# Attention and a routed feed-forward layer on one core: the drain as one sequence per engine, the tile table by one-hot tables, 63 tiles with a buffer each

**Trace summary.** One profiled execution on the slowest core, in us unless ns is written; L12 is line 12 of the kernel. 1 busy time (PEld: TensorE's weight loads), 2 busy tenths in 40 slices (PEclk: granted clock), 3 DMA queues, 4 the chain that ended last, 5 costly groups with the idle time before them and its releaser, 6 DMA issues.

```text
span 264.3 us, 6213 instructions
## 1 busy us (share of the span) xinstructions
PE 221.1 (84%) x1773; PEld 186.6 (71%) x1774; DVE 177.7 (67%) x689; ACT 161.8 (61%) x610; POOL 145.3 (55%) x180
## 2 busy tenths in 40 slices
PE   7929999999999999999778578969989998996000
PEld 7718788888888888888566467848879987994000
DVE  1784778988888889889994375534545554563086
ACT  2363899888888898888841235644666675664000
POOL 2399000455566655555456547775776776777200
PEclk9986999999999999999955589997999999999655
DMA  7802498222222211501016214433343443311395
GB/s 217 231 0 53 120 368 258 56 80 74 82 82 80 81 45 54 156 23 34 30 50 158 55 54 182 109 104 90 84 121 86 102 117 82 89 50 55 113 380 170
DMA packets 32014, 28.91 MB, mean 109 GB/s; under 512 B 4208, under 2 KB 29424, under 8 KB 31600
## 3 DMA queue, kind: packets, MB, share of 16 engines
q1 hardware_dynamic: 24816, 17.12, 23.6%
q0 software_dynamic: 3728, 8.46, 9.5%
q10 hardware_dynamic: 3440, 2.97, 3.5%
HBM read 17.97 MB, written 10.57 MB: 108 GB/s over the span
## 4 chain that ended last, share of the span: by engine, by line
PE 71%; DVE 14%; DMA 4%; issue 4%; ACT 3%; POOL 1%; DVEq 1%; SPq 1%; POOLq 0%; ACTq 0%
PE s_ps L1109 8%; PE s_ps L1176 7%; PE oT_ps L1187 6%; PE o_ps L1216 6%; PE q_ps L1068 5%; PE k_ps L1068 4%; PE v_ps L1083 4%; PE q_ps L1116 4%; PE k_ps L1116 4%; DVE x L1051 4%; PE s_ps L1138 4%; PE k_ps L1090 3%; PE q_ps L1090 2%; PE v_ps L1121 2%; PE oT_ps L1121 2%
## 5 line engine op out<-in xcount | busy, mean ns | idle before, releaser
L517 POOL DMA_INDIRECT lists<-xrow,slot x48 | 54.5, 1136 | 43.9 <-DVE xrow L745 33.7
L573 POOL DMA_INDIRECT results<-yg,xt x64 | 61.3, 958 | 23.6 <-issue 16.2
L600 ACT ACTIVATE prob<-s_ps,nmax 128x128 f32<-128x128 f32 x128 | 45.4, 372 | 15.1 <-DVE nmax L721 15.1
L614 ACT ACTIVATE yg<-y_sb,xt 128x128 f32<-128x128 f32 x48 | 19.3, 402 | 20.8 <-DVE y_sb L771 20.4
L1109 PE MATMUL s_ps<-w_sb,hidT 128*128 x192 | 29.7, 277 | 1.5 <-ACT hidT L617 1.5
L771 DVE TENSOR_TENSOR y_sb<-s_ps,b_sb 128x128 f32<-128x128 f32 x48 | 14.0, 292 | 22.3 <-PE s_ps L1109 22.1
L717 DVE TENSOR_REDUCE smax<-s_ps 128x4 f32<-128x512 f32 x32 | 22.3, 696 | 9.4 <-PE s_ps L1176 9.4
L600 ACT ACTIVATION_READ_ACCUMULATOR prob<-s_ps,nmax 128x1 f32 x128 | 26.8, 209 | 0.0
L1109 PEld LDWEIGHTS s_ps<-w_sb,hidT 128*128 128x128 f32 x192 | 25.2, 191 | 2.2 <-issue 2.2
L998 DVE TENSOR_TENSOR prob<-prob,rsum 128x512 f32<-128x512 f32 x32 | 23.6, 738 | 1.1
L533 POOL TENSOR_TENSOR rstd<-ve,neg_half 128x1 f32<-128x1 f32 x16 | 9.2, 574 | 21.2 <-DVE ve L970 20.9
(11 more groups left out here) (178 smaller groups left out, 536.4 us busy)
## 6 DMA issues: line engine op xcount, KB each, us to landing
xt<-lists SPq DMA_DIRECT2D x64, 65.0 KB, 1.9
w_sb<-in_L_ffn_W SPq DMA_DIRECT2D x32, 128.0 KB, 2.6
b_sb<-in_L_ffn_b SPq DMA_DIRECT2D x1, 2048.0 KB, 8.3
prod_sb<-results SPq DMA_DIRECT2D x4, 384.0 KB, 6.6
prod_sb<-results ACTq DMA_DIRECT2D x4, 384.0 KB, 7.6
lists<-filling ACTq DMA_DIRECT2D x1, 1040.0 KB, 11.0
b_sb<-in_L_ffn_b SPq DMA_DIRECT2D x1, 1024.0 KB, 12.1
results<-yg,xt POOLq DMA_INDIRECT x64, 2.2
```

The lines of the kernel that those rows point to most:

```text
L517: pool.indirect_dma_start(lists, bass.IndirectOffsetOnAxis(ap=slot[b % 2][:, k:k + 1], axis=0), xrow[b % ROWS][:, k, :], None).then_inc(li ...
L573: pool.indirect_dma_start(results, bass.IndirectOffsetOnAxis(ap=xt[j][:, DEST:DEST + 1].bitcast(I32), axis=0), yg[j][:, :], None).then_inc ...
L600: last = nc.scalar.activation(prob[p][:, g, c, :], s_ps[g][:, c, :], ACT.Exp, bias=nmax[p][:, g, c:c + 1], scale=SCALE, accum_out=psum_row ...
```

**Old kernel.**

| | before |
|---|---|
| time, median of 3 runs | 266.42 us |
| profiled execution: its own time, and its span | 266.11 us, 264.3 us |
| mean granted TensorE clock | 0.907 |
| PE busy | 221.1 us, 84% |
| DVE busy | 177.7 us, 67% |
| ACT busy | 161.8 us, 61% |
| POOL busy | 145.3 us, 55% |
| chain of waits, by engine | PE 71%, DVE 14%, DMA 4%, issue 4%, ACT 3% |

**Task.**

```python
x = x + xattn(layernorm(x), ctx)       # q, k, v, softmax over 128 keys, out, @ Wo + bo
h = layernorm(x)
raw_gate = softmax(h @ gate)           # 16 experts
mask = one_hot(top_k(raw_gate, 3)).sum
g = mask * raw_gate;  g = g / max(sum(abs(g)), 1e-12)
hidden = relu(einsum('btd,edh->bteh', h, W1) + b1)
expert_out = einsum('bteh,ehd->bted', hidden, W2) + b2
x = x + einsum('bte,bted->btd', g, expert_out)
```

**Change tried.** Every engine's program is written out from the end of the 16th pipeline step on: the work of the last batches and of the tiles stands in one fixed order per engine, with no drain steps and no loop. There are 63 tiles (the exact bound) where there were 64, and each has a buffer of its own in SBUF, laid over the buffers of the attention that are free by then. The table entries are loaded into registers four at a time on TensorE and VectorE, 16 at a time on the load queue. The order of the tiles changes: a tile is placed by its number within its expert's list and then by expert. Its place is computed with minima against constants and a sum, turned into a one-hot row, and multiplied on TensorE into the table. The constants are made on GpSimd in step 2 and on VectorE in steps 5 to 8. GpSimd scatters the first two tiles before it writes the last batch's list. The PSUM buffers of a tile's stages are single for the first 6, 6 and 10 tiles and double after that.

```diff
@@ -45,15 +45,16 @@
     LAG1, LAG2 = 1, 4
     TILES_MIN = ROUTED // P
     TILES_MAX = (ROUTED + E * (P - 1)) // P
-    UNROLL = 16
-    TILES = -(-TILES_MAX // UNROLL) * UNROLL
-    TURNS = TILES // UNROLL - 1
-
-    EARLY = UNROLL
+    TILES = TILES_MAX
+
+    EARLY = 16
     SURE = 11
+    REST = TILES - EARLY
...
+        TWO_XT, TWO_HT, TWO_Y = 6, 6, 10
+
+        def xT_ps(s):
+            return s_ps[1][:, 0, :] if s < TWO_XT or s % 2 else t_ps[:, 0:P]
+
+        def hT_ps(s):
+            return oT_ps[:, 0:HS, :] if s < TWO_HT or s % 2 else v_ps[:, 0:H].rearrange("p (c n) -> p c n", c=HS)
+
+        def y_ps(s):
+            return s_ps[0][:, 0, :] if s < TWO_Y or s % 2 else o_ps[:, 0:D]
+
+        def last_user(two_from, s):
+            if s < two_from:
+                return s - 1
+            if s % 2:
+                return s - 2 if s - 2 >= two_from else two_from - 1
+            return s - 2 if s - 2 >= two_from else -1
 
         x_in = [sem(f"x_in{g}") for g in range(NG)]
...
+        def load_rows(eng, rows, lane, first, count, most):
+
+            n = min(count, TILES - first)
+            _, got = nc.values_load_multi_w_load_instructions(
+                table[0:1, lane, first:first + n], engines=[eng.engine], min_val=0, max_val=most,
                 skip_runtime_bounds_check_because="VectorE bounds the table's entries")
-            return row
-
-        def draining(i):
...
@@ -445,25 +436,30 @@
 
             pipeline(step)
 
-            sp.wait_ge(table_a_ready, 2)
+            def load_tile(s):
+                sp.dma_start(xt[s][:, :], lists[bass.ds(rows[s], P), :]).then_inc(xt_in[s % BUFS], 16)
+
+            rows = [None] * TILES
+            sp.wait_ge(table_a_ready, 1)
             for r in range(ROWS):
                 sp.wait_ge(listed[r], 16 * TOP_K * len(range(r, SURE, ROWS)))
-            row_a = early_row(sp, 0, SPARE - P)
-            for s in range(EARLY):
-                sp.dma_start(xt[s][:, :], lists[bass.ds(row_a[s + LAG2], P), :]).then_inc(xt_in[s], 16)
+            load_rows(sp, rows, 0, 0, EARLY, SPARE - P)
+            for s in range(EARLY - 1):
+                load_tile(s)
+            sp.wait_ge(t_v, B)
+            load_tile(EARLY - 1)
 
             for r in range(ROWS):
                 sp.wait_ge(listed[r], 16 * TOP_K * len(range(r, B, ROWS)))
             sp.wait_ge(filled_in, 16)
             sp.wait_ge(spare_in, 16)
-            sp.wait_ge(table_ready, 2)
-
-            def tile_step(s, j, row):
-
-                sp.wait_ge(y_out[j], PER * (s - j))
-                sp.dma_start(xt[j][:, :], lists[bass.ds(row(0), P), :]).then_inc(xt_in[j], 16)
-
-            tiles(tile_step, 0, sp, 0, SPARE + (IDLE - 1) * P)
+            sp.wait_ge(table_ready, 1)
+            for s in range(EARLY, TILES):
+                if s % BUFS == 0:
+                    load_rows(sp, rows, 0, s, BUFS, SPARE + (IDLE - 1) * P)
+
+                sp.wait_ge(xt_in[s % BUFS], 16 * (s // BUFS))
+                load_tile(s)
             load_products(sp, 0)
...
+            def scatter(s):
+                j = s % BUFS
                 pool.wait_ge(yg_ready, s + 1)
-                pool.indirect_dma_start(results, bass.IndirectOffsetOnAxis(ap=xt[j][:, DEST:DEST + 1].bitcast(I32), axis=0),
+                pool.indirect_dma_start(results, bass.IndirectOffsetOnAxis(ap=xt[s][:, DEST:DEST + 1].bitcast(I32), axis=0),
                                         yg[j][:, :], None).then_inc(y_out[j], 16)
+
+            dests(B - 4)
+            row_is_whole(B - 4)
+            list_k(B - 4, 0)
+            rstd_of(B - 2)
+            list_k(B - 4, 1)
+            list_k(B - 4, 2)
+            dests(B - 3)
+            row_is_whole(B - 3)
+            list_k(B - 3, 0)
+            rstd_of(B - 1)
+            list_k(B - 3, 1)
+            list_k(B - 3, 2)
+            dests(B - 2)
+            lists_of(B - 2)
+            dests(B - 1)
+            scatter(0)
+            scatter(1)
+            pool.wait_ge(fill_at_ready, 1)
+            pool.indirect_dma_start(lists, bass.IndirectOffsetOnAxis(ap=fill_at[:, :], axis=0),
+                                    filling[:, 0:PART, :].rearrange("p r c -> p (r c)"), None).then_inc(filled_in, 16)
+            lists_of(B - 1)
+            for s in range(2, TILES):
+                scatter(s)
 
...
+            def bias_rows(s):
+
+                load_rows(dve, rows, 1, s, GROUP, E - 1)
+
+            def tile_step(s):
+                if is_tile(s) and s % GROUP == 0:
+                    bias_rows(s)
                 if is_tile(s - LAG2):
-                    k = (j - LAG2) % 2
-                    dve.wait_ge(m_y, s - LAG2 + 1)
-                    if was_tile(s - LAG2 - 2):
-                        dve.wait_ge(yg_ready, s - LAG2 - 1)
-                    nc.vector.tensor_tensor(y_sb[k][:, :], y_ps[k], b2_sb[:, bass.ds(expert(LAG2), 1), :].rearrange("p a d -> p (a d)"),
+                    k = s - LAG2
+                    dve.wait_ge(m_y, k + 1)
+                    if k >= 2:
+                        dve.wait_ge(yg_ready, k - 1)
+                    nc.vector.tensor_tensor(y_sb[k % 2][:, :], y_ps(k),
+                                            b2_sb[:, bass.ds(rows[k], 1), :].rearrange("p a d -> p (a d)"),
                                             ALU.add).then_inc(y_ready, 1)
                 if is_tile(s - LAG1):
-                    k = (j - LAG1) % 2
-                    dve.wait_ge(m_h, s)
-                    nc.vector.tensor_tensor(hid[k][:, :], h_ps[k], b1_sb[:, bass.ds(expert(LAG1), 1), :].rearrange("p a h -> p (a h)"),
-                                            ALU.add).then_inc(hid_ready, 1)
...
+            def full_before():
                 dve.wait_ge(full_step, 3)
-                nc.vector.tensor_tensor_scan(full_ends[:, :], ones_f[:, :], full_f[:, :], 0.0, ALU.mult, ALU.add).then_inc(full_step, 1)
-
-            def pass_full_tiles():
+                dve.wait_ge(pair_step, 6)
+                nc.vector.tensor_tensor(full_older[:, :, :], older[:, 0:4, 0:E],
+                                        full_f[:, None, :].to_broadcast([P, 4, E]), ALU.min).then_inc(full_step, 1)
+
+            def full_places():
                 dve.wait_ge(full_step, 4)
-                nc.vector.tensor_scalar(full_passed[:, :], full_ends[:, :], tile_f[:, :], None, ALU.is_le).then_inc(full_step, 1)
-
-            def start_full_tiles():
+                nc.vector.tensor_reduce(full_at.rearrange("p c z -> p (c z)"), full_older[:, :, :], AX_X, ALU.add).then_inc(full_step, 1)
+
+            def full_are_valid():
                 dve.wait_ge(full_step, 5)
-                nc.vector.tensor_tensor(full_starts[:, :], full_passed[:, :], full_ends[:, :], ALU.mult).then_inc(full_step, 1)
-                nc.vector.tensor_reduce(full_expert[:, :], full_passed[:, :], AX_X, ALU.add).then_inc(full_step, 1)
-
-            def largest_start():
+                nc.vector.tensor_tensor(full_valid[:, :], full_at[:, :, 1], full_at[:, :, 0], ALU.subtract).then_inc(full_step, 1)
+
+            def full_hots():
                 dve.wait_ge(full_step, 6)
-                nc.vector.tensor_reduce(full_start[:, :], full_starts[:, :], AX_X, ALU.max).then_inc(full_step, 1)
-
-            def full_offset():
-                dve.wait_ge(full_step, 8)
-                nc.vector.tensor_scalar(full_off[:, :], full_start[:, :], -float(P), tile_row[:, :], ALU.mult,
-                                        ALU.add).then_inc(full_step, 1)
-
-            def full_entries():
-                dve.wait_ge(full_step, 9)
-                nc.vector.scalar_tensor_tensor(out=full_entry[:, 0:1], in0=full_expert[:, :], scalar=float(REGION),
-                                               in1=full_off[:, :], op0=ALU.mult, op1=ALU.add).then_inc(full_entry_ready, 1)
-                nc.vector.tensor_scalar(full_entry[:, 1:2], full_expert[:, :], float(E - 1), None, ALU.min).then_inc(full_entry_ready, 1)
+                for c in range(2):
+                    nc.vector.tensor_scalar(full_hot[:, c, :], step_f[:, 0:EARLY], full_at[:, c, 0:1], full_valid[:, c:c + 1],
+                                            ALU.is_equal, ALU.mult).then_inc(full_hot_ready, 1)
+
+            def full_are_early():
+                dve.wait_ge(full_hot_ready, 2)
+                nc.vector.tensor_reduce(full_early[:, :], full_hot.rearrange("p c t -> p (c t)"), AX_X, ALU.add).then_inc(full_step, 1)
+
+            def own_are_early():
+                dve.wait_ge(full_step, 7)
+                nc.vector.tensor_scalar(own_early[:, :], own[:, :], full_early[:, :], None, ALU.mult).then_inc(own_ready, 1)
 
             def table_of_full():
                 dve.wait_ge(t_tab_a, 1)
-                dve.wait_ge(table_a_ready, 1)
-                nc.vector.tensor_copy(table_a[0:1, :, LAG2:LAG2 + EARLY],
-                                      v_ps[0:1, 0:2 * EARLY].rearrange("p (a t) -> p a t", a=2)).then_inc(table_a_ready, 1)
-
```

(224 more changed lines are left out.)

612 lines of the change are left out of this document (267 added, 345 removed).

**Outcome.** Run time went down by 3.7%.

The changed kernel takes 256.48 us (median of four runs, 255.57 to 257.87) where the kernel before takes 266.33 us (four runs, 266.2 to 267.15). The ratio is 0.9628, with a 95% interval of 0.9574 to 0.9683, which is faster. The profiled execution has a span of 255.4 us against 264.3.

The account below looks back on a forecast made before the run. It took GpSimd's scatters, one every 1.26 us, as the bound nearly everywhere after the change. From 266.4 us it took 7.3 for the earlier last scatter and added 0.8 of losses: 259.9 us, range 256 to 263.5 us.

Parts of the forecast that it names:

- two engines are nearly tied in the tile stage: Tile stage: GpSimd issues one scatter every 1.26 us, TensorE runs at 1.21 us a tile in the loop.
- GpSimd becomes the bound nearly everywhere: Tile stage: without refill (4.7 us too much), loop-turn stops and one tile, TensorE ends well earlier, leaving GpSimd as bound.
- GpSimd's last scatter set the end before: Tile stage before: 64 scatters start over 83.7 us, only 4.1 us of it waiting; the last, at 245.48 us, sets the end.
- two scatters ahead of the last lists leave 60 steps behind the fill, not 63: GpSimd after the fill: 5.07 us to the next scatter, then 60 gaps of 1.26 us without waiting; last scatter at 238.2 us.
- the fill comes 0.6 us later and the drain otherwise takes the same time: Drain: two scatters fall partly into GpSimd's 2.88 us wait, delaying the fill 0.6 us to 157.3 us; otherwise its time is unchanged.
- the wait of the norm for VectorE: Drain before: last batch's norm waited from 145.15 to 149.23 us; the fill time was still taken as unchanged.
- 0.8 us is lost to small operations and to TensorE falling behind: Pipeline and tile stage: about 0.8 us lost to added small operations and TensorE falling behind 1.26 us a tile during register loads.
- The sum: Whole kernel: 266.4 us less 7.3 us from the earlier last scatter, plus 0.8 us of losses, gives 259.9 us.
- register loads every four tiles might stop TensorE for a microsecond each: Later 47 tiles: stops cost 12 us and last counts come 3 us late, giving 270 us; chance of slower 0.04.

**Why the prediction was right in its direction, and what it missed.**

**The main cause of the measured gain** is that TensorE's tiles, which held up the end before, now come 17.1 us earlier (its last output matmuls start at 225.82 us, not 242.91), so that GpSimd's row of indirect DMAs no longer waits and sets the end itself. GpSimd issues one every 1.26 us (0.96 us and 0.30 of issue). Before the change it waited 9.1 us in all between the last batch's norm and the last scatter, 5.0 of them in the drain and 4.1 among the scatters; now it waits 0.3. With one scatter fewer (1.3 us) and a norm 1.05 us later in the profiled run that makes the 9.0 us by which the last scatter comes earlier. That this row sets the end now, and did not before, is shown by leaving 24 of the later scatters out: the kernel after then starts its last scatter 9.7 us sooner after the norm (8.5 us for the same tile), the kernel before 0.5 us sooner.

- **That two engines are nearly tied in the tile stage, and that GpSimd becomes the bound nearly everywhere.** This held. TensorE's last output came 17.1 us earlier, and the kernel won only 9. With the refill between tiles 15 and 16 put back, which made TensorE's last output 1.5 us later after the norm, the kernel took 256.45 us, and the last scatter started 90.76 us after the norm where it was 90.83.
- **That GpSimd's last scatter set the end before.** Only in part. The end followed the last scatter, but GpSimd's row could not end before TensorE's last four tiles, which left the loop late; relieving GpSimd alone brought 0.5 us. So the 4.1 us of waiting among the scatters could be won only on TensorE's side.
- **That two scatters ahead of the last lists leave 60 steps behind the fill, not 63.** The count from fill to last scatter was exact (80.86 us, 80.9 predicted; the sum reckons a gap at 1.264 us where it says 1.26), but the two scatters saved nothing by themselves. Put back behind the lists they left the last scatter at 236.28 us (236.46 with them ahead); put ahead in the kernel before they brought nothing, ratio 1.0033 (1.0 to 1.0066). Their two steps were paid in another place, between the norm and the fill, where GpSimd had no wait left for them to fall into.
- **That the fill comes 0.6 us later and the drain otherwise takes the same time.** This is the term that failed: predicted 157.3 us, measured 155.60. Its place was known at 151.76 us, 4.5 us sooner than before. The prediction named the wait of the norm for VectorE (4.1 us) and did not count its end as a gain. It is now 0.3 us, and from the norm's use to the fill's place it takes 5.25 us where it took 7.06, with TensorE at its upper clock level (granted clock 1.00) from 145 us on, where it was 0.56 up to 155. Nearly all of the 5.0 us that GpSimd waited in the drain was won.
- **That 0.8 us is lost to small operations and to TensorE falling behind.** TensorE never held the row up, so that part was nothing. The norm of the batch third from the end started at 129.40 us where it was 129.19: 0.2 us for all the added small operations up to there. The last norm came 1.05 us later in the profiled run, and that loss is already in the fill's 155.60.
- **The sum** was 6.5 us, the medians say 9.85. 1.7 us of the difference is the fill, 0.8 the loss that was set against the gain; the rest is the difference between the profiled run and the medians. The range of 256 to 263.5 us held 256.48 only at its edge. That the sum came as near as it did is partly luck: it counted 2.5 us less 0.6 for the two scatters moved ahead, which were not saved, and left out the 5.0 us of waiting in the drain, less 1.05 for the later norm, which were.
- **That register loads every four tiles might stop TensorE for a microsecond each**, the strongest way to be slower. With loads of four the distance of two outputs stays mostly at 1.21 us, and is 1.5 at most from 180 us on. With loads of sixteen TensorE's last output came 1.9 us later after the norm, and the time was 257.17 us.

What part of the drain's gain comes from the order of VectorE's work and what from the clock, no run here separates: all three traces with the old order have a granted clock of 0.50 to 0.66 in the drain and a wait of the norm of 3.8 to 4.1 us. The number of entries in one register load is a small part of it: with sixteen instead of four the norm waited 0.7 us instead of 0.3. That the order freed VectorE is argued from the rows alone. How much of TensorE's 17.1 us came from each part of the change was not tested either.

The trace shows where the last scatter's time goes: its record lasts 0.96 us, and its data landed 2.2 us after its start (a piece of the chain that ended last: start, us, what):

```profile
236.46 2.22 DMA results<-yg,xt
```

The Trainium skill, Perfetto Trace Analysis, section "DMA Instruction — SWDGE (GPSIMD)", says that such an instruction's record ends when the descriptors have been generated, not when the data have moved. The trace agrees. By that GpSimd's row is work of making descriptors, and the DMA engines that carry it out were busy for 16% of the time from 206 to 222 us.

**What to carry to other kernels.**

Count an engine's steps with their issue time, not its busy share: GpSimd, busy for 57% of the span and 76% of the stretch from 206 to 222 us, was full from one end of the tile stage to the other. When two engines are nearly tied, what the change frees on one is worth only the distance to the other (17 us freed, 9 delivered), and everything it frees beyond that is slack, as putting the refill back and loading sixteen table entries at a time showed. Moving an operation within a full row gained nothing; ending the waits in that row gained nearly all of them once the other engine had been made faster too, so list the waits of the coming bound from the first point where it could run without a break, here the last batch's norm, not only in the stage under change.

**What the runs showed of the hardware.**

GpSimd's indirect DMAs of 128 rows start one every 1.264 us in an unbroken row, whatever their order.

The four runs of the kernel after differ by 2.3 us. The two with a mean granted clock of 0.931 and 0.933 took 255.57 and 255.77 us, those with 0.921 and 0.915 took 257.19 and 257.87. The kernel before spreads as widely, 264.14 to 267.43 us over 24 runs. The start of the last norm differs with TensorE's clock in the stretch before it. The granted clock from 135 to 145 us and the start of the norm were 1.00 and 144.16 us with the refill put back, 1.00 and 143.88 with half of the scatters out, 0.77 and 145.48 with the two scatters behind the last lists, 0.76 and 145.63 in the kernel after, 0.70 and 146.13 with loads of sixteen table entries. The first, third and fourth have the same program up to there; the second differs from them only in the six transfers that fill the results array and in waits for them. The eight matmuls of the last output projection took 2.05 us in the kernel after and 1.14 us with the refill put back. Stretches of the kernel after, and then of the one with the refill put back (length; busy us and instructions of PE, PEld, DVE, ACT and POOL; granted clock, DMA share, GB/s):

```profile
130.00:132.00 2.00, 0.98 (x15) 0.58 (x11) 1.93 (x9) 1.36 (x8) 0.12 (x1) 1.00 0.00 0
132.00:134.00 2.00, 1.65 (x9) 1.51 (x9) 1.90 (x8) 1.75 (x11) 1.04 (x1) 0.76 0.42 98
```

```profile
130.00:132.00 2.00, 0.98 (x17) 0.74 (x13) 1.93 (x8) 1.20 (x7) 0.27 (x2) 1.00 0.00 0
132.00:134.00 2.00, 1.64 (x12) 1.35 (x12) 1.93 (x7) 1.90 (x11) 0.88 (x1) 1.00 0.32 80
```

In both TensorE was busy for 0.98 of the 2 us before. In the one its clock then fell, to 0.76 over these 2 us and to 0.50, which is 1.2 GHz, over the next two; in the other it stayed at 1.00, and what decided it the runs do not show. The later norm passes into the end one for one, since only GpSimd's fixed row follows: from the norm to the last scatter it was 90.76 to 90.84 us in all four kernels with the new order and 63 scatters. The Trainium skill, TensorE: Matmul & The Clock Gate, Part 1, names these two levels, 1.2 and 2.4 GHz, and ties them to how busy the engine has been; the fall behind a half-idle stretch agrees with it. Behind the same half-idle stretch the other run shows no fall.
